# Filler matmuls in a chain of attention layers: counts from a table, with new places and banks

### What is the reference?

```python
# l0: causal self attention, cross attention to ctx, feed-forward; 16 heads of 8
# l1: masked self attention, cross attention with a bias per head, feed-forward of 512
# l2: cross attention (8 heads of 16), then a recurrence over the tokens
energy = jnp.einsum('bhsk,bhtk->bhst', Q, K)
score = jax.nn.softmax(energy / sqrt(dk) + bias, axis=-1)     # masks where the layer has them
out = jnp.einsum('bhst,bhtk->bhsk', score, V)
x = _layernorm(x + out @ Wo, g, b)
...
def step(s, u_t):                    # l2
    s = jax.nn.silu(s @ A.T) + u_t
    return (s, s)
...
# l3: causal self attention, cross attention to target rows, gelu feed-forward, layer norm
```

### Which lines change?

Each piece of TensorE's program takes its number of fillers from a string with one character a piece. A filler has 384 columns for 512, in columns 128 to 511 of its bank. There are new places: between the two halves of a `turn`, and ahead of the recurrence. There are new banks: the second turned bank, free scores banks, and `mixed`, in which fillers add zeros (start=False) between the parts of an attention; a matmul of zeros that covers `mixed` is run once at the start. In a turn the wait for the copied half comes ahead of the wait for the probabilities, and in the second phase the wait for the verdict stands ahead of the fillers of the first `values`. The tables' digits add up to 264 in the first and 82 in the second phase, and 8 for 6 fillers run at the start.

```diff
-FILLER = 512
-FILLED_SHARE = 0.8
-FILLED_SHARE3 = 0.9
-FILLER_TIME = 0.22
-MOST_FILLERS = 24
-FIRST_FILLERS = 6
+FILLER = 384
+FIRST_FILLERS = 8
...
+TURNED_BANK2 = 6
+MIXED_BANK = 7
+COUNTS = "0123456789abcdefghijklmnopqrstuvwxyz"
...
     def idle_bank(self):
         if not self.turned:
             return TURNED_BANK
-        last = self.last_in.get(LANES_BANK)
-        return LANES_BANK if last is None or last.k <= self.seen[last.lane] else None
-
-    def fillers(self, part, bank):
-
-        wait = 0.0 if bank is None or part == "none" else self.clock.waited * (FILLED_SHARE3 if self.jobs[0][0].layer == "l3" else FILLED_SHARE)
-        self.before[len(self.order) - 1] = bank, min(MOST_FILLERS, int(wait / FILLER_TIME))
-        self.clock.waited = 0.0
+        if self.mixed:
+            return MIXED_BANK
+        free = [LANES_BANK] + [b for parity in range(2) if all(g % 2 != parity for g in self.held) for b in scores_banks(parity)]
+        free = [b for b in free if self.last_in.get(b) is None or self.last_in[b].k <= self.seen[self.last_in[b].lane]]
+        return free[0] if free else None
+
+    def fillers(self, part, bank, last=False):
+
+        if part == "none":
+            return
+        at = len(self.order) - 1
+        self.before[at] = bank, COUNTS.index(next(self.filler_counts, "0")) * (bank is not None)
+        if part == "turn":
+            self.between[at] = TURNED_BANK2, COUNTS.index(next(self.filler_counts, "0"))
         if part in ("turn", "values"):
             self.turned = part == "turn"
+        if part == "values":
+            self.mixed = not last
...
+FILLERS1 = (
+    "50400690303102010000050000080060000006300000300072000010000c1027007100000000000000040000020080000000"
+    "0a000000000810000200000000060000004000081000000000001001000000000000000100000000000000009000000004p1"
+    "00042081a0000000081a0000039100006")
+FILLERS3 = (
+    "000004001007103000000700002c20220081000000000800003c205")
...
         def keep_warm(pe, bank, times):
 
-            out = chain_ps[:, :] if bank == LANES_BANK else turned[:, 0, :]
             for _ in range(times):
-                pe.matmul(out, filler[:, 0:P], filler[:, :], start=True, stop=True)
+                pe.matmul(warm_bank[bank], filler[:, 0:P], filler[:, :], start=bank != MIXED_BANK, stop=True,
+                          skip_group_check=True)
...
                 for half in range(2):
 
+                    if gi >= 1:
+
+                        pe.wait_ge(sig[f"kept{half}"], gi)
+                    if half == 1 and ph != REDO:
+                        keep_warm(pe, *plan.between[at])
                     pe.wait_ge(sig["probs_ready"], 2 * gi + half + 1)
-                    if gi >= 1:
-
-                        pe.wait_ge(sig[f"kept{half}"], gi)
...
+                if ph == 3 and at == first_values:
+
+                    pe.wait_ge(verdict, 1)
+                if ph != REDO and at in plan.before:
                     keep_warm(pe, *plan.before[at])
...
+            keep_warm(pe, TURNED_BANK, PLAN1.at_end)
             for lane in range(TILES):
                 pe.wait_ge(signals[1][f"step_done{lane}"], PLAN1.counts[lane]["step"])
...
             keep_warm(pe, TURNED_BANK, FIRST_FILLERS)
+
+            pe.matmul(mixed[:, :], filler[:, 0:P], filler[:, 0:1].to_broadcast([P, 512]), start=True, stop=True)
```

More of the change, by code:

```diff
@@ L31 @@
 ROW_TILE = 32
-FILLER = 512
-FILLED_SHARE = 0.8
-FILLED_SHARE3 = 0.9
-FILLER_TIME = 0.22
-MOST_FILLERS = 24
-FIRST_FILLERS = 6
-CHECK_FILLERS = 4
+FILLER = 384
+FIRST_FILLERS = 8
 SCAN_FILLER = 224
@@ L266, in __init__ @@
         self.ready = {}
-        self.waited = 0.0
     def on_pe(self, start, time):
-        self.waited = max(0.0, start - self.pe)
         self.pe = max(self.pe, start) + time
@@ L286, in core @@
             self.on_pe(self.half_exp[gi] + SIGNAL, 0.43 * share)
-            waited = self.waited
             t = self.on_pe(self.exp[gi] + SIGNAL, 0.43 * share) + DRAIN
-            self.waited = waited
             self.act = max(self.act, t) + 0.5 * share
@@ L327, with __init__ @@
 class Plan:
-    def __init__(self, jobs, first, behind, fills, early, kept):
+    def __init__(self, jobs, first, behind, fills, early, kept, fillers):
         self.jobs = jobs
@@ L337, in __init__ @@
         self.kept_by_dve = [engine == "D" for engine in kept]
+        self.filler_counts = iter(fillers)
         self.lanes = [s for _, s in jobs]
@@ L344, in __init__ @@
         self.at = {}
-        self.before = {}
+        self.before, self.between = {}, {}
         self.turned = False
+        self.mixed = jobs[0][0].layer != "l3"
         self.seen = [0] * TILES
@@ L392, in __init__ @@
             self.pop(lane)
+        self.at_end = COUNTS.index(next(self.filler_counts, "0"))
     def beside_core(self, what, n):
@@ L412, in scores @@
             self.fill()
+        bank = self.idle_bank()
         self.freed[group] = [self.last_in.pop(b) for b in scores_banks(group) if b in self.last_in]
-        self.part("scores", group)
+        self.part("scores", group, bank)
         self.held.add(group)
@@ L421, in bank, with part @@
         return min([LANES_BANK] + idle, key=lambda b: max(self.clock.bank[b], self.clock.pe) + SCORES_BANK_COST * (b != LANES_BANK))
-    def part(self, part, group):
+    def part(self, part, group, bank="now"):
         n, m = self.groups[group]
@@ L426, in part @@
         a, s = self.jobs[n]
-        bank = self.idle_bank()
+        if bank == "now":
+            bank = MIXED_BANK if part == "values" and group == 0 else self.idle_bank()
         if m == 0 and part in ("scores", "values"):
@@ L430, in part @@
         self.clock.core(part, a, s, group, self.ready(a, s) if part == "scores" and m == 0 else 0.0)
-        self.fillers(part, bank)
+        self.fillers(part, bank, m == a.groups - 1)
     def idle_bank(self):
@@ L515 @@
 KEPT3 = "DADDDDDD"
+FILLERS1 = (
[4 more added lines that the diff above has]
+    "000004001007103000000700002c20220081000000000800003c205")
 PLAN1 = Plan([(L0S, 0), (L0S, 1), (L0C, 0), (L0C, 1), (L1C, 0), (L1C, 1), (L1S, 0), (L1S, 1), (L2A, 0), (L2A, 1)],
-             FIRST1, [background(s) for s in range(TILES)], FILLS1, EARLY1, KEPT1)
-PLAN3 = Plan([(L3S, 0), (L3C, 0)], FIRST3, BEHIND3, FILLS3, EARLY3, KEPT3)
+             FIRST1, [background(s) for s in range(TILES)], FILLS1, EARLY1, KEPT1, FILLERS1)
+PLAN3 = Plan([(L3S, 0), (L3C, 0)], FIRST3, BEHIND3, FILLS3, EARLY3, KEPT3, FILLERS3)
 def build(nc, t):
@@ L758, in _ @@
                         .then_inc(sig[f"step_done{st.lane}"], 1)
+        warm_bank = {b: scores[:, b, P:P + FILLER] for b in range(LANES_BANK)} | {
+                     LANES_BANK: chain_ps[:, P:P + FILLER], TURNED_BANK: turned[:, 0, P:P + FILLER],
+                     TURNED_BANK2: turned[:, 1, P:P + FILLER], MIXED_BANK: mixed[:, P:P + FILLER]}
         def keep_warm(pe, bank, times):
-            out = chain_ps[:, :] if bank == LANES_BANK else turned[:, 0, :]
             for _ in range(times):
-                pe.matmul(out, filler[:, 0:P], filler[:, :], start=True, stop=True)
+                pe.matmul(warm_bank[bank], filler[:, 0:P], filler[:, :], start=bank != MIXED_BANK, stop=True,
+                          skip_group_check=True)
         def tensor_phase(pe, ph, plan, sig, need):
@@ L819, in core_scores, with core_turn @@
                 last.then_inc(sig["scores_ready"], 1)
-            def core_turn(n, m):
+            def core_turn(n, m, at):
                 a, s = plan.jobs[n]
@@ L824, in core_turn @@
                 for half in range(2):
-                    pe.wait_ge(sig["probs_ready"], 2 * gi + half + 1)
                     if gi >= 1:
                         pe.wait_ge(sig[f"kept{half}"], gi)
+                    if half == 1 and ph != REDO:
+                        keep_warm(pe, *plan.between[at])
+                    pe.wait_ge(sig["probs_ready"], 2 * gi + half + 1)
                     for q in range(2):
@@ L930, in tensor_phase @@
             for at, (kind, n, m) in enumerate(plan.order):
-                if ph != REDO:
+                if ph == 3 and at == first_values:
+                    pe.wait_ge(verdict, 1)
+                if ph != REDO and at in plan.before:
                     keep_warm(pe, *plan.before[at])
@@ L935, in tensor_phase @@
                 elif kind == "turn":
-                    core_turn(n, m)
+                    core_turn(n, m, at)
                 elif kind == "values":
-                    if ph == 3 and at == first_values:
-                        pe.wait_ge(verdict, 1)
                     core_values(n, m)
```

### Where does the old version spend its time?

One profiled execution on the slowest core, in us unless ns is written; L12 is line 12 of the kernel. 1 busy time (PEld: TensorE's weight loads), 2 busy tenths in 40 slices (PEclk: granted clock), 3 DMA queues, 4 the chain that ended last, 5 costly groups with the idle time before them and its releaser, 6 DMA issues.

```text
span 268.9 us, 5581 instructions; the slowest of 8 cores (261.2 to 268.9 us)
## 1 busy us (share of the span) xinstructions
PE 223.8 (83%) x1983; PEld 144.9 (54%) x1983; DVE 149.1 (55%) x557; ACT 147.7 (55%) x528; POOL 20.5 (8%) x60
## 2 busy tenths in 40 slices
PE   7788697979887787799899888895979988897892
PEld 3454465546555464466566564462659645544541
DVE  1654574687585657545767847635530474447532
ACT  3067554057775686554787751466338756518630
POOL 7000011110011011000000123110200000010011
PEclk9999997999999999957999999998689997999999
DMA  5998899910000000000000000000000000000000
GB/s 122 291 277 215 258 347 334 314 56 2 0 5 0 0 2 2 0 0 4 1 2 0 2 1 1 2 1 0 2 0 2 0 1 2 1 2 0 2 0 18
DMA packets 3776, 15.30 MB, mean 57 GB/s; under 512 B 800, under 2 KB 2464, under 8 KB 2848
## 3 DMA queue, kind: packets, MB, share of 16 engines
q1 hardware_dynamic: 3744, 14.89, 17.9%
HBM read 14.82 MB, written 0.07 MB: 55 GB/s over the span
## 4 chain that ended last, share of the span: by engine, by line
PE 47%; ACT 22%; DVE 20%; issue 7%; POOL 1%; DMA 1%; SPq 0%; POOLq 0%; ACTq 0%; DVEq 0%
ACT probs L1092 16%; PE scores L816 9%; PE turned L832 9%; PE mixed L852 7%; PE chain_ps L871 5%; PE scores L871 4%; ACT probs_t L1105 4%; DVE minus_max_raw L1198 3%; PE turned L764 3%; DVE probs L1193 3%; PE scores L986 2%; PE turned L988 2%; DVE X L1254 1%; PE scores L810 1%; DVE stats L1227 1%
## 5 line engine op out<-in xcount | busy, mean ns | idle before, releaser
L1092 ACT ACTIVATE probs<-probs,minus_max 128x256 f32<-128x256 f32 x96 | 47.5, 496 | 27.2 <-DVE minus_max L1193 18.1
L832 PE MATMUL turned<-ident,probs 128*128 128x128 f32 x336 | 51.6, 296 | 9.4 <-ACT probs L1092 9.4
L832 PEld LDWEIGHTS turned<-ident,probs 128*128 128x128 f32 x336 | 39.6, 150 | 21.5 <-ACT probs L1092 15.2
L1092 ACT ACTIVATE probs<-scores,minus_max 128x256 f32<-128x256 f32 (+1 forms) x80 | 35.1, 458 | 26.6 <-DVE minus_max L1202 18.3
L764 PE MATMUL turned<-filler 128*128 128x512 bf16 x163 | 44.7, 393 | 1.3 <-POOL filler L730 1.3
L1105 ACT ACTIVATE probs_t<-turned 128x512 f32<-128x512 f32 (+1 forms) x61 | 33.1, 575 | 10.7 <-PE turned L832 10.7
L1193 DVE CUSTOM_DVE_ANT_0 probs<-scores,bias 128x256 f32<-128x256 f32 x64 | 23.7, 419 | 13.9 <-PE scores L816 13.9
L1214 DVE COPY probs_t<-turned 128x512 f32<-128x512 f32 (+1 forms) x27 | 18.3, 680 | 17.8 <-PE turned L832 17.7
L1198 DVE TENSOR_REDUCE minus_max_raw<-scores 128x2 f32<-128x512 f32 (+1 forms) x32 | 19.8, 620 | 12.3 <-PE scores L816 11.9
L764 PEld LDWEIGHTS turned<-filler 128*128 128x128 bf16 x163 | 15.5, 103 | 15.7 <-issue 4.7
L753 POOL TENSOR_TENSOR variance<-moments,eps 128x1 f32<-128x1 f32 x21 | 4.1, 194 | 243.0 <-DVE moments L1229 243.0
(11 more groups left out here) (224 smaller groups left out, 323.3 us busy)
## 6 DMA issues: line engine op xcount, KB each, us to landing
bias<-in_bias SPq DMA_DIRECT2D x4, 2048.0 KB, 33.1
w_l<-in_w_l SPq DMA_DIRECT2D x2, 1024.0 KB, 15.9
rows<-in_rows SPq DMA_DIRECT2D x1, 1728.0 KB, 16.2
rows<-in_rows SPq DMA_DIRECT2D x1, 448.0 KB, 7.0
w_l<-in_w_l SPq DMA_DIRECT2D x1, 384.0 KB, 13.7
w_l<-in_w_l SPq DMA_DIRECT2D x1, 320.0 KB, 5.7
w_l<-in_w_l SPq DMA_DIRECT2D x1, 192.0 KB, 3.0
w<-in_w SPq DMA_DIRECT2D x1, 192.0 KB, 18.4
```

The lines of the kernel that those rows point to most:

```text
L832: last = pe.transpose(turned[:, half, q * S + c * P:q * S + (c + 1) * P], probs[gi % 2][:, 2 * half + q, c * P:(c + 1) * P], ident[:, :])
L1092: last = act.activation(probs[gi % 2][:, pos, 0:seen], src, ACT.Exp, bias=minus_max[:, gi % 2, pos:pos + 1], scale=-1.0 if a.added else 1. ...
```

### How long did it take before?

| | |
|---|---|
| time, median of 3 runs | 273.8 us (272.16 to 275.2) |
| profiled execution's own time | 270.7 us |
| its span on the slowest core, core 7 | 268.9 us |
| spans of the cores | 261.2 to 268.9 us |
| TensorE matmul busy | 223.8 us, 83% |
| VectorE busy | 149.1 us, 55% |
| ScalarE busy | 147.7 us, 55% |
| chain that ended last | PE 47%, ACT 22%, DVE 20%, issue 7% |

### Did it help?

Faster: a run takes 3.3% less time than it did.

The kernel after takes 263.22 us (262.28 to 263.92, 4 runs) beside 273.27 us before (272.16 to 275.2, 4 runs). The ratio is 0.967, 95% interval 0.962 to 0.972: faster by 3.3%. The profiled execution took 263.92 us with a span of 262.1 us.

A forecast was written before the change was run, and what follows sets the result against it. No single engine was taken to bound the kernel; its chain alternates between TensorE, ScalarE and VectorE. From 273.8 us, 6 us of clock won back less 1.5 us of surplus fillers gave 269.3 us, range 263.0 to 276.0 us.

The forecast's parts named there:

- the change pays in clock: TensorE's granted clock on the slowest core: what the change can win back is clock, 6 us; chance 0.60 of over 1% faster.
- 2.1 us for a hundredth of clock: Cores 7 and 1: mean clocks 0.947 and 0.983, spans 7.7 us apart, read as 2.1 us for each hundredth.
- the clock would rise to about 0.975: Slowest core: mean granted clock from 0.947 to about 0.975, 2.8 hundredths at 2.1 us, 6 us back.
- 1.5 us of surplus fillers would fall on the chain: TensorE's waits: fillers that end after the wait they fill, put at 1.5 us against the gain.
- the waits of two groups only: TensorE's waits for probabilities before the turns, 9.4 us, and before the largest group of value products, 6.8 us.
- count of 163 old fillers: Old fillers taken as 163 of 512 columns, 83 thousand columns, busy for 44.7 us.
- as forecast (73): New fillers, 136 thousand columns, expected busy for 73 us by columns, 28 us more than the old ones.
- The forecast's way to the other side: Middle of kernel: fillers that wait for nothing, a fifth of 28 us on the chain, 279.3 us; slower by over 1%: 0.16.

### Why was the prediction wrong in size and right in direction?

The main cause of the 10.05 us is the fillers in new places, which keep TensorE at full clock through waits in which the kernel before had no bank for a filler or left the bank unused. With the old fillers untouched, these 98 added and the waits in their new order, the kernel took 263.08 us, against 263.22 us for the whole change; with the new order alone, it took 271.18 us, and 272.63 us without either. With all of the change but these 98 it took 269.07 us. So they are worth 5.9 to 8.1 us, by what else is there. With as many columns added at the old places alone it took 274.46 us, so it is not the amount.

**That the change pays in clock: right.** The granted clock of the slowest core rose from 0.947 to between 0.997 and 1.000 in the four executions of after, and the transposes' busy time fell from 51.6 to 47.5 us. The forecast read 2.1 us for a hundredth of clock from the spans of two cores. By luck two cores gave the right size: a line through the spans and clocks of all eight cores in 17 executions of before gives 2.0 us. The 5.0 to 5.3 hundredths are then 10.0 to 11.1 us, an estimate; 10.05 us were measured. The profiled pair alone shows less, 268.9 to 262.1 us, as the profiled execution of before, 270.7 us, was a quick one. The Trainium skill, in "TensorE: Matmul & The Clock Gate", section "A second HAM failure mode: psum-queue depth-cycling", describes a clock that goes between two levels because TensorE idles briefly again and again between groups of matmuls. The trace of before agrees with that description: on core 7, in l2's attention, idle times of 1.13, 0.26 and 1.75 us within 6.36 us, then eight transposes in 1.97 us instead of 1.09.

**That the clock would rise to about 0.975: wrong, and the main miss.** This term was put at 2.8 hundredths, 6 us; it measured 5.0 to 5.3 hundredths. Only about half of the lost clock was taken as recoverable, with no row behind the half. The trace of before had more to go by. Around the fall at 186 us on its slowest core, the gap between the two halves of the transposes and the wait of 1.75 us ahead of the values held no filler at all, and the new table puts one and ten there. After the change, every stretch of 10 us on every core, but for those from 250 us on, shows a granted clock of 1.00. The slowest core has the most clock to win back, and the time is its time: on average over all cores and executions the span fell by only 5.6 us (265.8 to 260.2).

**That 1.5 us of surplus fillers would fall on the chain: too much.** In l2's attention the way from the last scores to their values is 6.36 us with 3 fillers and 6.36 us with 19. Over the whole kernel some surplus may be left: at the 0.997 that is the cores' mean clock after, the line through the cores of before gives 259.8 us, and the cores after take 260.2 us on average. By this estimate the surplus is about 0.4 us. The forecast compared the added busy time with the waits of two groups only; but TensorE was idle for 45.1 us in all, of which 26.6 are left. Its count of 163 old fillers was also too low, as it took those of the turned bank alone; the lanes' bank held 18 more. The new ones took 72.3 us, as forecast (73), but the addition is 23.1 us and not 28.

**The forecast's way to the other side, 279.3 us by fillers that lengthen the chain with no gain in clock: not taken by this change, though surplus does cost.** With the same number of columns given out by the old rule, the kernel took 274.46 us, 1.0% more than before. It left the waits ahead of the values at 11.1 us for 12.2, and a core with a clock of 0.987 took 266.7 us instead of 263.1. Its cores' mean clock rose to 0.978 from 0.967, but a line through their spans reaches 265.2 us at full clock, where that of before reaches 259.2: by this estimate 6 us of surplus ate the gain in clock.

**What is not settled.** The fillers in the values' bank alone brought 2.9% (ratio 0.971) and those of the other new places alone 3.5% (0.965), more together than the 3.7% (0.963) of both. The time is that of the slowest of eight cores, and not each core loses its clock at each place, so such parts do not add up; their intervals overlap (0.955 to 0.987 and 0.952 to 0.978). For the fall at 180 to 200 us the traces are clear: it was on six of eight cores before and on all eight with the new places taken out, and on none wherever the other new places had their fillers, ten of them in a free scores bank. For the earlier falls they are not. At 30 to 50 us two of four cores fell with the values' bank alone, three of eight with the other new places alone, and none with both. At 110 to 130 us one core fell without the values' bank, and one with all 98 fillers and the old counts, which took 266.62 us in that execution. With the new counts and none of the 98, no core fell there, so the new counts may matter in the middle; the times do not show it (263.08 for 263.22 us). The share of the new order of waits (0.992, 0.984 to 1.000) cannot be told from none.

### What carries over to other kernels?

To judge a change of fillers, list the stretches in which the granted clock falls on any core, and look at the idle times just ahead of each: what counts is whether those waits can now hold a filler, not how many columns are added. A filler needs a bank that nobody reads; an accumulating bank will do too, if zeros are added to it without a start. And where the metric is the slowest of eight cores, recovery counts from the unluckiest core's clock, not from the mean: here 10.05 us in the time, but 5.6 us in the mean span of the cores.

### What did the runs show of the hardware that was not expected?

- Short waits were enough. Before, on core 7, the clock fell at 186 us, and none of the idle times just ahead of it (1.13, 0.26 and 1.75 us, the last still running) was above 1.75 us. With the new places taken out, TensorE on core 7 was busy for 2.77 of 5.30 us at the same point of the program, and its clock was 0.64 in the next 4.7 us, in which it never paused. At full clock (2.4 GHz) eight transposes take 1.09 us and at the lower level (1.2 GHz) 1.97 us.
- The same program with the same waits does not fall alike on all cores: before, seven of eight cores lost clock at 30 to 50 us, four at 100 to 130, six at 180 to 200. No run shows what picks the cores. The spans follow it, by about 2.0 us for a hundredth of a core's clock, and so does the time: the slowest core's mean clock lay between 0.922 and 0.973 in 17 executions. The kernel before ran between 268.5 and 276.0 us in these 17, the kernel after between 262.3 and 263.9 us in 4.
